# One 2 MB DMA per unit in place of two 1 MB halves, in a block-attention kernel

## What was changed

In memory, x and out are laid out by unit: partition p of a unit holds both halves one after the other, 16 KB in a row, as in the slot. Units 1 to 15 are loaded by one DMA each, and units 0 to 14 stored by one DMA each, issued where the second half was stored before. Unit 0 is still loaded, and unit 15 stored, in halves. The load of a unit waits for the one store of the unit eight before it, and TensorE waits for x once a unit. The host's reordering follows.

```diff
+        def dram_unit(t, u):
+            first = 128 * HALVES * sum(part_size(v) for v in range(u))
+            return t[first:first + 128 * HALVES * part_size(u)].rearrange("(p f) -> p f", p=128)
+
+        def slot_unit(u):
+            return X[:, u % SLOTS, 0:HALVES * part_size(u)]
...
+            def load(u):
+                sp.dma_start(slot_unit(u), dram_unit(x, u)).then_inc(x_loaded[u % SLOTS][0], 16)
...
             for u in range(1, SLOTS):
-                for h in range(HALVES):
-                    load(u, h)
+                load(u)
             for u in range(SLOTS, UNITS):
-                for h in range(HALVES):
-
-                    sp.wait_ge(out_stored[u % SLOTS][h], times(u - SLOTS))
-                    load(u, h)
+                sp.wait_ge(out_stored[u % SLOTS][0], times(u - SLOTS))
+                load(u)
...
-            def store(u, h):
+            def store(u):
+                act.wait_ge(out_kept, kept_before(u, HALVES))
+                act.dma_start(dram_unit(out, u), slot_unit(u)).then_inc(out_stored[u % SLOTS][0], 16)
...
-                if u:
-                    store(u - 1, 0)
                 if u + 2 < UNITS:
                     keep(u + 2, 0, 2)
                 if u + 1 < UNITS:
                     exponential(u + 1)
                 if u:
-                    store(u - 1, 1)
+                    store(u - 1)
...
             for h in range(HALVES):
-                store(LAST, h)
+                store_half(LAST, h)
...
-                    if kind == Q:
+                    if kind == Q and (u == 0 or h == 0):
                         pe.wait_ge(x_loaded[u % SLOTS][h], times(u))
```

More of the change, by code:

```diff
@@ L150, in block_attention_kernel @@
         block = ctx.enter_context(nc.Block())
-        def dram_part(t, u, h):
-            first = 128 * (HALVES * sum(part_size(v) for v in range(u)) + h * part_size(u))
-            return t[first:first + 128 * part_size(u)].rearrange("(p f) -> p f", p=128)
+        def dram_unit(t, u):
[3 more added lines that the diff above has]
+            return X[:, u % SLOTS, 0:HALVES * part_size(u)]
         def slot_part(u, h):
@@ L166, in _, with load_half @@
         def _(sp):
-            def load(u, h):
-                sp.dma_start(slot_part(u, h), dram_part(x, u, h)).then_inc(x_loaded[u % SLOTS][h], 16)
+            def load_half(u, h):
+                half = dram_unit(x, u)[:, h * part_size(u):(h + 1) * part_size(u)]
+                sp.dma_start(slot_part(u, h), half).then_inc(x_loaded[u % SLOTS][h], 16)
+            def load(u):
+                sp.dma_start(slot_unit(u), dram_unit(x, u)).then_inc(x_loaded[u % SLOTS][0], 16)
             first = slice(0, at["bias"].stop)
             rest = slice(at["bias"].stop, params.shape[1])
-            load(0, 0)
+            load_half(0, 0)
             sp.dma_start(par[:, first], params[:, first]).then_inc(w_loaded, 16)
-            load(0, 1)
+            load_half(0, 1)
             sp.dma_start(par[:, rest], params[:, rest]).then_inc(rest_loaded, 16)
             for u in range(1, SLOTS):
-                for h in range(HALVES):
-                    load(u, h)
+                load(u)
             for u in range(SLOTS, UNITS):
-                for h in range(HALVES):
-                    sp.wait_ge(out_stored[u % SLOTS][h], times(u - SLOTS))
-                    load(u, h)
+                sp.wait_ge(out_stored[u % SLOTS][0], times(u - SLOTS))
+                load(u)
             for u in range(UNITS - SLOTS, UNITS):
-                for h in range(HALVES):
-                    sp.wait_ge(out_stored[u % SLOTS][h], times(u))
+                sp.wait_ge(out_stored[u % SLOTS][0], times(u))
+            sp.wait_ge(out_stored[LAST % SLOTS][1], 16)
         @block.gpsimd
@@ L255, in exponential, with store_half @@
                                      accum_out=rowsum[:, g:g + 1]).then_inc(exped, 1)
-            def store(u, h):
+            def store(u):
+                act.wait_ge(out_kept, kept_before(u, HALVES))
+                act.dma_start(dram_unit(out, u), slot_unit(u)).then_inc(out_stored[u % SLOTS][0], 16)
+            def store_half(u, h):
                 act.wait_ge(out_kept, kept_before(u, h + 1))
-                act.dma_start(dram_part(out, u, h), slot_part(u, h)).then_inc(out_stored[u % SLOTS][h], 16)
+                half = dram_unit(out, u)[:, h * part_size(u):(h + 1) * part_size(u)]
+                act.dma_start(half, slot_part(u, h)).then_inc(out_stored[u % SLOTS][h], 16)
             act.wait_ge(w_loaded, 16)
@@ L553 @@
         image, part = divmod(core, parts)
-        pixels = [pixels_of(padded[image], unit).reshape(-1) for unit in units[part]]
+        pixels = [pixels_of(padded[image], unit).reshape(HALVES, 128, -1).swapaxes(0, 1).reshape(-1)
+                  for unit in units[part]]
         in_maps.append({"x": np.concatenate(pixels), "params": at_end if part else inside})
@@ L564 @@
             count = ch * PATCH * PATCH * columns * sides
-            made = results[core]["out"][first:first + count].reshape(shape)
+            made = results[core]["out"][first:first + count].reshape(128, HALVES, -1).swapaxes(0, 1).reshape(shape)
             out[image, :, row:row + sides * PATCH, column * PATCH:(column + columns) * PATCH] = (
```

## The computation

```python
y = einsum('oc,bchw->bohw', w_ptg, x) + b_ptg[None, :, None, None]   # 48 channels, padded to 512 x 512
y = pixel_unshuffle(pixel_unshuffle(y, 8), 4)       # blocks of 4 x 4 tokens
sa = softmax(einsum('bik,bjk->bij', qn, qt), axis=2)   # 16 x 16 for each block, no scale
o = einsum('bij,bjc->bic', sa, g)
o = pixel_shuffle(pixel_shuffle(o, 4), 8)[:, :, :H8, :W8]
return einsum('oc,bchw->bohw', w_out, o) + b_out[None, :, None, None] + x   # x: (4, 64, 504, 504) f32
```

## Where the time went without the edit

| | |
|---|---|
| median time (2 runs) | 205.45 us (204.49 to 206.41) |
| profiled execution: time / span of its slowest core | 205.87 us / 204.3 us |
| spans of the eight cores | 199.1 to 204.3 us |
| TensorE (matmul) busy | 175.7 us (86%) |
| VectorE busy | 137.8 us (67%) |
| ScalarE busy | 77.6 us (38%) |
| moved by DMA | 65.59 MB, mean 321 GB/s |
| median from issue to landing: 1 MB load / 1 MB store | 27.3 us / 23.2 us |

### Its profile

One profiled execution on the slowest core, in us unless ns is written; L12 is line 12 of the kernel. 1 busy time (PEld: TensorE's weight loads), 2 busy tenths in 40 slices (PEclk: granted clock), 3 DMA queues, 4 the chain that ended last, 5 costly groups with the idle time before them and its releaser, 6 DMA issues.

```text
span 204.3 us, 5344 instructions; the slowest of 8 cores (199.1 to 204.3 us)
## 1 busy us (share of the span) xinstructions
PE 175.7 (86%) x2087; PEld 57.2 (28%) x2087; DVE 137.8 (67%) x240; ACT 77.6 (38%) x158; POOL 4.0 (2%) x19
## 2 busy tenths in 40 slices
PE   6497999999999999999999999999998888887100
PEld 1123242423232424242323323242324133332000
DVE  0004248788888879796978878888776695975900
ACT  2065645353534343545443444353352534210000
POOL 4000000000000000000000000000001100000000
PEclk9999999999999999999999999999999999999755
DMA  4999999999999999999999999999999999999981
GB/s 143 258 316 319 345 321 353 343 396 340 329 319 320 321 326 323 320 331 328 327 317 333 328 328 337 323 311 320 327 334 321 344 386 374 343 359 341 372 315 52
DMA packets 9527, 65.59 MB, mean 321 GB/s; under 512 B 1184, under 2 KB 1312, under 8 KB 5408
## 3 DMA queue, kind: packets, MB, share of 16 engines
q1 hardware_dynamic: 4896, 32.69, 54.9%
q10 hardware_dynamic: 4608, 32.57, 40.4%
HBM read 32.69 MB, written 32.57 MB: 319 GB/s over the span
## 4 chain that ended last, share of the span: by engine, by line
PE 43%; DMA 31%; DVE 14%; issue 4%; ACT 2%; DVEq 0%; ACTq 0%; SPq 0%
PE PS L377 26%; DMA out<-X 15%; DMA X<-x 13%; DVE X L333 10%; PE PS L431 7%; PE PS L410 5%; PE PS L391 4%; DMA par<-params 3%; DVE OF L321 3%; ACT QKG L237 1%; PE PS L397 1%; DVE GT L316 1%; ACT QKG L242 0%; DVEq L48 0%; ACT QKG L239 0%
## 5 line engine op out<-in xcount | busy, mean ns | idle before, releaser
L377 PE MATMUL PS<-X,par 128*32 128x512 f32 (+2 forms) x768 | 95.7, 603 | 5.3 <-DMA par<-params 2.9
L333 DVE SCALAR_TENSOR_TENSOR X<-PS,par,X 128x512 f32<-128x512 f32 (+2 forms) x128 | 84.3, 722 | 0.1
L242 ACT ACTIVATE QKG<-PS,par 128x496 f32<-128x496 f32 (+1 forms) x84 | 57.1, 681 | 66.2 <-PE PS L377 61.1
L431 PE MATMUL PS<-OF,par 32*128 32x512 f32 (+2 forms) x256 | 36.7, 626 | 4.7 <-DVE X L333 3.7
L316 DVE STREAM_TRANSPOSE GT<-QKG 128x1024 f32<-128x1024 f32 x16 | 19.9, 1245 | 30.7 <-ACT QKG L239 16.7
L377 PEld LDWEIGHTS PS<-X,par 128*32 128x32 f32 x768 | 19.6, 111 | 58.3 <-issue 56.3
L321 DVE STREAM_TRANSPOSE OF<-PS 128x1024 f32<-128x1024 f32 x16 | 20.0, 1249 | 4.9 <-PE PS L410 4.8
L391 PE MATMUL PS<-QKG 128*64 128x64 f32 x512 | 19.2, 225 | 4.0 <-issue 2.4
L391 PEld LDWEIGHTS PS<-QKG 128*64 128x64 f32 x512 | 16.6, 137 | 17.4 <-issue 17.4
L410 PE MATMUL PS<-GT,PT 32*32 32x256 f32 x512 | 21.4, 386 | 0.1
L431 PEld LDWEIGHTS PS<-OF,par 32*128 32x128 f32 x256 | 10.6, 182 | 14.0 <-issue 13.7
(11 more groups left out here) (19 smaller groups left out, 16.9 us busy)
## 6 DMA issues: line engine op xcount, KB each, us to landing
X<-x SPq DMA_DIRECT2D x16, 1024.0 KB, 27.3
out<-X ACTq DMA_DIRECT2D x16, 1024.0 KB, 23.2
X<-x SPq DMA_DIRECT2D x14, 992.0 KB, 27.2
out<-X ACTq DMA_DIRECT2D x14, 992.0 KB, 25.9
X<-x SPq DMA_DIRECT2D x2, 768.0 KB, 26.0
out<-X ACTq DMA_DIRECT2D x2, 768.0 KB, 9.3
par<-params SPq DMA_DIRECT2D x1, 64.0 KB, 9.4
par<-params SPq DMA_DIRECT2D x1, 51.5 KB, 6.5
```

The costliest lines, as they stand in the source:

```text
L242: nc.scalar.activation(kept, made, ACT.Identity, bias=bias[:, kind:kind + 1]).then_inc(qkg_kept, 1)
L333: nc.vector.scalar_tensor_tensor(out=place, in0=made, scalar=bias[:, OUT_BIAS:OUT_BIAS + 1], in1=place, op0=ALU.add, op1=ALU.add).then_inc ...
L377: mm = nc.tensor.matmul(PS[quarter(r), proj_bank(u, j), 0:row_size(u)], W[:, kind, :], slot_rows(u, h, r, 1), start=True, stop=True)
L431: mm = nc.tensor.matmul(PS[:, out_bank(u, h) + q, 0:ROWS * PARTCOLS * size], WO[quarter(q), :], mixes, start=True, stop=True)
```

## Measured

Slower: a run takes 2.8% more time than it did.

The changed kernel takes 210.95 us (median of 12 runs, 209.26 to 211.72) against 205.03 us (10 runs): ratio 1.0284, 95% interval 1.0253 to 1.0316. It is slower by 5.9 us, just outside the predicted range. The profiled execution took 210.51 us, its slowest core 209.0; the cores of one die had a slightly lower clock in it, and since it lies among the other runs it is used here.

A forecast was written before the change was run, and what follows sets the result against it. The prediction took TensorE and the full DMA engines to bound the kernel together. From 205.45 us it added 5 for late computation, took off 2 for the tail and 2 for the rate: 206.4; it predicted 206.2 us, range 201.8 to 210.

The forecast's parts named there:

- The credit for the rate: DMA over some 150 us: 16 KB packets raise the rate 1 to 1.5%, ending about 2 us earlier.
- the credit for the tail: Behind the computation's end: the 9.7 us tail shrinks by 1 to 3 us, as stores have had time to drain.
- The first term: At unit 15: its load lands near 171.5, TensorE starts about 5 us late, computation ends near 199.8 instead of 194.6.
- DMA and TensorE limit the kernel together: Mid-kernel: TensorE busy 19.6 of 20 us, DMA engines full from 20 to 195 us; the eight-slot lead is gone at unit 15.

## Afterwards

### Why the prediction was wrong

The forecast was 206.2 us with a range of 201.8 to 210; the measured time is 210.95, 2.8% above the kernel before. It rested on the sum 205.45 + 5 - 2 - 2 us: 5 us for a computation that ends later, 2 us back because the tail behind it would shrink, 2 us back for a better DMA rate. The credit for the rate came to nothing, and the credit for the tail to nothing in the mean of the cores. The first term was near in size, for a reason other than the one given.

The main cause of the slowdown is the merging of waits, not the size of packets. With the old DMAs of 1 MB and 8 KB packets, but each load waiting for both stores of its slot, TensorE waiting for both halves and the two stores issued together, the kernel took 211.1 us, ratio 1.0247 (1.0171 to 1.0324), against 1.0284 for the change itself; up to about 1% might still be the size of DMA and packet. Of the merged waits, those of the loads are what hurts by itself: with only the loads held together, at both ends, the ratio is 1.0112 (1.0064 to 1.0159), with only the stores together 0.9954 (0.9918 to 0.9990). The two together cost more than their parts. The traces fit this explanation: stores in lumps take away the short tail that halved stores give a late computation (7.3 us in place of 4.1 with the loads together).

1. **DMA and TensorE limit the kernel together, and unit 15 is where the lead ends: held in the main.** The DMA engines stay full to 180 us in both kernels. Putting the load of unit 1 back in halves brought the transpose of p of the third unit, a mark of where TensorE is early on, from 46.1 to 42.4 us (42.2 before) and yet left the kernel at 212.8 us; TensorE then waited 5.3 us for the later loads. Time won early is worth nothing while the loads behind it set the pace. But the last load that TensorE waits for is that of unit 14, in the changed kernel and in that variant.

2. **The load of unit 15, the last, lands near 171.5, TensorE waits for it and starts unit 15 about 5 us late, so that the computation ends near 199.8: right in size by luck, wrong in its route.** The load was to be issued near 145.6 us and to take 25 to 27; on the slowest core it was issued at 151.8 and took 19.0, and the two misses cancel to 170.8. No core waited for it: it landed at 167.9 in the mean, and TensorE began unit 15 at 170.6 (167.3 before). What the prediction missed is that a whole unit 1 comes late too: TensorE waits 2.25 us for it on the slowest core, and its next 32 matmuls take 5.46 in place of 3.85 us at a lower granted clock. Four cores wait 0.99 to 2.24 us for unit 14. With unit 1 in halves it is the other way round: no late start, and 5.3 us of waiting for late loads. Either lateness covers the other; they don't add up. The computation ends 4.0 us later in the mean (199.7 against 195.7) and 7.8 us later on the slowest core.

3. **The tail shrinks by 1 to 3 us, since the stores have had time to drain: this step failed in the mean of the cores.** From the issue of the last store to the end it takes 7.1 us, where it was 6.2: longer by 0.9. On the slowest core it does shrink, from 9.7 to 6.6 us, but the 9.7 us that the prediction took were the longest of the eight cores. The earlier stores did drain, but nothing followed them. On the slowest core the stores of units 12, 13 and 14 are issued at 179.0, 188.4 and 198.2 us, each has landed by the time the next is issued, to within 0.2 us, and 3.5 MB is left to store from 198.2 us on. The DMA engines are idle 10.1 us after 180 us, against 4.3. The expected shrinking is real where the stores stay in halves: with only the loads together the tail was 4.1 us. With unit 14 stored in halves, on top of unit 1 loaded in halves, it fell from 6.9 to 4.4 us, and the kernel from 212.8 to 210.0 us.

4. **A rate 1 to 1.5% higher through 16 KB packets, worth 2 us: this step failed.** It was an estimate from the unequal cost of load and store packets, 60% and 39% of the engines' time for like bytes. With packets twice as large the shares are 58.6% and 40.7%, and the rate in the mean of the cores is 328 GB/s from 120 to 160 us in both kernels, so the credit is 0. Nearly the same share for half as many packets is not what a fixed cost of each packet would give; where the unequal share comes from stays open.

The parts add up in the mean span of the eight cores: 4.0 us for the end of the computation and 0.9 for the tail, from 201.9 to 206.9 within rounding. These are the profiled executions. The medians over all executions whose cores are on record are 202.8 and 206.9 us for the mean span, and 204.6 and 209.4 for the slowest core's: some 4 us are the late mean, and the rest is that the cores differ more among themselves. What stays open is why pairing the stores alone lets unit 15 begin 1.3 us earlier (166.0), and why pairing only the last seven units' stores cost 0.9% (1.0046 to 1.0143) where pairing all cost nothing.

### What to carry to other kernels

When a kernel streams through slots at a full DMA rate, the grain of a transfer is a wait at both of its ends: a load that waits for a whole unit's store, and a consumer that waits for the whole load. Halving the number of packets bought nothing here at 8 KB, while the coarser grain cost 2.5% (1.7 to 3.2) with the packets unchanged. Before crediting a shorter tail to drained queues, ask when the last stores can be issued: here the tail behind a late computation was 4.1 us where the stores were issued in halves as they were made, and about 7 where they were issued unit by unit.

### What the runs showed of the hardware

- Two queues that share the engines had unlike rates when their packets and DMAs were unlike. With 16 KB stores beside 8 KB loads the stores moved 4.86 MB in 25 us and the loads 3.27, against 4.03 and 4.06 with 8 KB in both; a load's landing went from 27.3 to 38.7 us, and the kernel to 225.1 us. The Trainium skill, page DMA: Bandwidth & Descriptors, section Queues, rings and completion order, says that each engine takes turns between the queues with work for it and changes over only at packet boundaries; the trace agrees in direction, at 1.49 times the bytes, less than the factor of 2 that strict turns would give, an estimate from the packet sizes. That the packet does it, and not the size of the DMA (2 MB beside 1 MB), is not shown.
- From 8 to 16 KB the rate of a full set of engines didn't move: 328 GB/s in the mean of the eight cores, loads and stores mixed, all eight streaming.
- A wait of TensorE can be paid for again afterwards: in the kernel before with its loads together, behind a wait of 2.38 us, with the granted clock at 0.58 in the window of 160 to 165 us, 16 matmuls took 3.64 us in place of 1.85. After a wait of 1.12 us, in the changed kernel with unit 1 in halves, they took 1.87. The length of the wait alone doesn't decide it: core 6 of the changed kernel waited 2.41 us for unit 1, longer than the slowest core's 2.25, and its next 32 matmuls took 3.85 us at full clock, not 5.46.

```profile
19.79 3.85 PE L384 MATMUL PS<-X,par 128*32 128x496 f32 x32 [2.41 <-DMA X<-x]
```
